# Moving context, mask, row-vector and weight requests behind the first key stacks in a four-block transformer kernel

### Which function is being tuned?

```python
ln_out = layernorm(hidden_states, ln1_s, ln1_b)
qkv = ln_out @ w_qkv + b_qkv
q, k, v = jnp.split(qkv, 3, axis=-1)
ctx = merge_heads(attention(split_heads(q), split_heads(k), split_heads(v), ltor_mask))
attn_out = ctx @ w_ao + b_ao
x = hidden_states + attn_out
ln_out = layernorm(x, ln2_s, ln2_b)
q = ln_out @ w_q + b_q
kv = encoder_states @ w_kv + b_kv          # encoder_states: the context
k, v = jnp.split(kv, 2, axis=-1)
ctx = merge_heads(attention(split_heads(q), split_heads(k), split_heads(v), cross_mask))
cross_out = ctx @ w_co + b_co
x = x + cross_out
```

### Which lines change?

SP runs the first bounce of a stream before it asks for the stream's cross masks, key mask, context and state. POOL asks for w_qkv alone at first; the other weights of the first place and the far part of the row vectors (`cbv` and behind) are asked for once the second stream's keys are split, and so are the reloads of round two that stood at n0. ScalarE asks only for the near part of the row vectors. POOL adds the bias row to the residual only behind the normalised rows (`ln_xn`). The lists of turns are not changed, nor is VectorE but for one wait.

```diff
 SP
             def batch(it, z):
                 b = it * STREAMS + z.s
-                yield "n0"
-                sp.dma_start(z.ctxT, arg["ctxT"][b].rearrange("(c p) t -> p c t", p=P)).then_inc(z.c_in.sem, 16)
+                yield from bounce(it, z, 0)
                 if it:
                     sp.wait_ge(z.out_ok.sem, z.out_ok.at(it - 1, 1))
                 sp.dma_start(c2(z.c_add), arg["cmask"][b].rearrange("(c p) t -> p c t", p=P)).then_inc(z.cm_in.sem, 16)
                 sp.dma_start(c2(z.c_mT), arg["cmaskT"][b].rearrange("(c p) t -> p c t", p=P)).then_inc(z.cm_in.sem, 16)
                 sp.dma_start(z.kmc[:, :], arg["kmaskT"][b]).then_inc(z.km_in.sem, 16)
+                sp.dma_start(z.ctxT, arg["ctxT"][b].rearrange("(c p) t -> p c t", p=P)).then_inc(z.c_in.sem, 16)
                 sp.dma_start(z.stb[:, :], arg["shift"][b]).then_inc(z.st_in.sem, 16)
                 sp.dma_start(z.s0b[:, :], arg["state0"][b]).then_inc(z.st_in.sem, 16)
-                yield from bounce(it, z, 0)
                 yield from bounce(it, z, 1)
 POOL
+            def load_head():
+                pool.dma_start(W["w_qkv"], arg["W_w_qkv"].rearrange("(c p) m -> p c m", p=P)).then_inc(w_head.sem, 16)
...
-            load_first("w_qkv")
-            pool.wait_ge(batches[1].x_in.sem, 16)
-            for n in PLACES[0][0][1:]:
-                load_first(n)
+            load_head()
...
                 yield "n0"
-                if last and it:
-                    replace(it - 1, 1, 0, "fr")
-                    replace(it - 1, 2, 0, "g")
                 pool.wait_ge(z.x_in.sem, z.x_in.at(it, 1))
                 power(it, z, 0)
+                yield "N0"
                 if it:
                     pool.wait_ge(z.out_ok.sem, z.out_ok.at(it - 1, 1))
                 pool.wait_ge(w_rows.sem, 16)
+                pool.wait_ge(z.ln_xn.sem, z.ln_xn.at(it, 1))
                 residual(z, "ao", 0, 1)
+                if last:
+                    pool.wait_ge(z.k_parts.sem, z.k_parts.at(it, 1))
+                    if it == 0:
+                        load(0, 0)
+                        pool.dma_start(rvec[:, NEAR:NRV], arg["rvec"][0, NEAR:NRV].partition_broadcast(P)
+                                       ).then_inc(w_rows2.sem, 16)
+                    else:
+                        replace(it - 1, 1, 0, "fr")
+                        replace(it - 1, 2, 0, "g")
                 yield "n1"
                 added(it, z, "ao")
                 power(it, z, 1)
+                yield "N1"
+                pool.wait_ge(z.ln_xn.sem, z.ln_xn.at(it, 2))
+                pool.wait_ge(w_rows2.sem, 16)
                 residual(z, "co", 1, 0)
...
                 power(it, z, 2)
+                yield "N2"
+                pool.wait_ge(z.ln_xn.sem, z.ln_xn.at(it, 3))
                 residual(z, "mo", 0, 1)
...
                 if last and it + 1 < ROUNDS:
                     replace(it, 0, 0, "no")
+                    load_head()
 TensorE
                 yield "q0"
-                weights(it, 0, 0)
+                pe.wait_ge(w_head.sem, w_head.at(it, 1))
                 feats(it, z, "sq", W["w_qkv"], 0, z.actT, after="ln0")
...
                 yield "o0"
+                weights(it, 0, 0)
                 tokens(it, z, "ao", z.actT, W["w_ao"], after="sa_c")
 ScalarE
-            act.dma_start(rvec[:, :], arg["rvec"][0].partition_broadcast(P)).then_inc(w_rows.sem, 16)
+            act.dma_start(rvec[:, 0:NEAR], arg["rvec"][0, 0:NEAR].partition_broadcast(P)).then_inc(w_rows.sem, 16)
 VectorE
                 yield "v1"
+                dve.wait_ge(w_rows2.sem, 16)
                 put_values(it, z, "cv", 1, 0, "cbv")
```

More of the change, by code:

```diff
@@ L195 @@
 NRV = sum(c for _, c in RV)
+NEAR = RV_AT["cbv"][0]
 WT = (("w_qkv", 2, 768), ("w_ao", 2, 256), ("w_q", 2, 256), ("w_kv", 2, 512), ("w_co", 2, 256),
@@ L536, in build @@
         w_first = Signal("w_first", 2, 16)
-        w_rows, w_const = Signal("w_rows", 1, 16), Signal("w_const", 3, 16)
+        w_rows, w_rows2, w_const = Signal("w_rows", 1, 16), Signal("w_rows2", 1, 16), Signal("w_const", 3, 16)
         w_smask = Signal("w_smask", 1, 16)
         w_keep = Signal("w_keep", 1, 16)
-        w_in = [[Signal(f"w_in{i}_{j}", len(u), 16) for j, u in enumerate(uses)] for i, uses in enumerate(PLACES)]
+        w_in = [[Signal(f"w_in{i}_{j}", len(u) - ("w_qkv" in u), 16) for j, u in enumerate(uses)]
+                for i, uses in enumerate(PLACES)]
+        w_head = Signal("w_head", 1, 16)
         set_pad = Signal("set_pad", 2)
@@ L671, in load @@
                 for n in PLACES[place][use]:
[L672 to L676, removed]
+                    if n != "w_qkv":
+                        pool.dma_start(W[n], arg["W_" + n].rearrange("(c p) m -> p c m", p=P)
+                                       ).then_inc(w_in[place][use].sem, 16)
+            def load_head():
+                pool.dma_start(W["w_qkv"], arg["W_w_qkv"].rearrange("(c p) m -> p c m", p=P)).then_inc(w_head.sem, 16)
             def load_late():
```

### Where does the old version spend its time?

How to read it: one execution, slowest core, us unless ns; L and a number is a source line. 1 busy time by engine, 2 the same in 40 slices (tenths; PEclk the granted TensorE clock), 3 DMA queues, 4 the chain that set the end, 5 groups by cost and what they waited for, 6 DMA issues and landing times.

```text
span 1309.8 us, 15659 instructions
## 1 busy us (share of the span) xinstructions
PE 985.1 (75%) x5560; PEld 615.9 (47%) x5560; DVE 851.4 (65%) x2468; ACT 415.8 (32%) x809; POOL 90.8 (7%) x115
## 2 busy tenths in 40 slices
PE   3587667788878577696765776978878886877786
PEld 2244423573457243475552443536714662446664
DVE  3977667429621778788669867772494128878775
ACT  1033113320762177321120330332207622861203
POOL 2001300120001100000020000001100020000000
PEclk9697758996899679898785986868959995897888
DMA  6601720067003500000074006000950042000000
GB/s 218 127 1 65 180 50 1 1 169 178 19 1 70 147 2 2 1 1 1 16 209 98 1 13 137 1 1 5 237 107 18 1 100 53 2 2 1 1 1 16
DMA packets 45117, 73.61 MB, mean 56 GB/s; under 512 B 5920, under 2 KB 36512, under 8 KB 42408
## 3 DMA queue, kind: packets, MB, share of 16 engines
q1 hardware_dynamic: 38752, 48.86, 17.3%
q0 software_dynamic: 6144, 22.29, 5.1%
q10 hardware_dynamic: 144, 1.47, 0.3%
HBM read 58.15 MB, written 14.25 MB: 55 GB/s over the span
## 4 chain that ended last, share of the span: by engine, by line
PE 45%; DVE 29%; issue 9%; ACT 9%; DMA 6%; SPq 1%; POOL 1%; DVEq 0%; POOLq 0%; ACTq 0%
PE psS L800 11%; PE psO L927 7%; DVE psS L1468 5%; PE psB L896 5%; ACT pt L1189 4%; PE psS L807 4%; PE psS L851 3%; PE psS L976 3%; PE psB L909 3%; DVE psB L1520 3%; DVE rmax L1468 2%; DVE stk L1697 2%; DVE psB L1524 2%; PE psS L828 2%; PE psB L912 2%
## 5 line engine op out<-in xcount | busy, mean ns | idle before, releaser
L1189 ACT ACTIVATE pt<-psB 128x512 f32<-128x512 f32 x320 | 185.9, 600 | 352.0 <-PE psB L912 263.3
L1468 DVE CUSTOM_DVE_ANT_0 psS<-psS,pm 128x256 f32<-128x256 f32 (+1 forms) x512 | 232.7, 525 | 42.3 <-PE psS L851 41.5
L851 PE MATMUL psS<-stk 96*128 96x256 bf16 (+1 forms) x640 | 180.7, 396 | 73.7 <-DVE rmax L1468 27.2
L896 PE MATMUL psB<-stk 98*128 98x256 bf16 (+1 forms) x768 | 153.5, 304 | 29.3 <-ACT psB L1201 10.6
L851 PEld LDWEIGHTS psS<-stk 96*128 96x128 bf16 x640 | 61.0, 114 | 179.3 <-DVE rmax L1468 114.9
L800 PE MATMUL psS<-actT,place 128*128 128x256 f32 x448 | 118.8, 420 | 27.9 <-issue 10.2
L927 PE MATMUL psO<-pt,pm 128*32 128x256 f32 x1536 | 114.9, 421 | 20.3 <-ACT oh L1207 15.0
L896 PEld LDWEIGHTS psB<-stk 98*128 98x128 bf16 (+1 forms) x768 | 69.3, 106 | 98.3 <-ACT pt L1189 26.2
L800 PEld LDWEIGHTS psS<-actT,place 128*128 128x128 f32 x448 | 91.8, 211 | 48.7 <-issue 24.0
L1416 DVE TENSOR_TENSOR res<-psS,res 128x512 f32<-128x512 f32 x24 | 16.6, 691 | 144.5 <-PE psS L807 66.1
L703 POOL TENSOR_TENSOR rstd<-veps,mhalf 128x2 f32<-128x2 f32 x28 | 20.0, 715 | 1094.8 <-DVE veps L1400 900.9
(11 more groups left out here) (191 smaller groups left out, 1448.6 us busy)
## 6 DMA issues: line engine op xcount, KB each, us to landing
scr_q<-stk SPq DMA_DIRECT2D x16, 384.0 KB, 3.0
stk<-scr_q SPq DMA_DIRECT2D x16, 384.0 KB
stk<-scr_q SPq DMA_DIRECT2D x16, 256.0 KB
place<-in_W_w POOLq DMA_DIRECT2D x4, 1024.0 KB, 7.6
place<-in_W_m POOLq DMA_DIRECT2D x4, 1024.0 KB, 6.5
stk<-scr_q SPq DMA_DIRECT2D x16, 128.0 KB
place<-in_W_w_qkv POOLq DMA_DIRECT2D x2, 768.0 KB, 5.8
scr_k0la<-stk SPq DMA_DIRECT2D x2, 768.0 KB, 6.5
```

The costliest lines, as they stand in the source:

```text
L851: mm = pe.matmul(t[:, j * keys:j * keys + keys], qs[0:rows, h0 + j, qc * P:qc * P + P], ks[0:rows, (h0 + j) // per, :], start=True, stop=True)
L896: mm = pe.matmul(t[:, j * S:j * S + S], ks[0:full_rows, hh // per, c * P:c * P + P], qs[0:full_rows, hh, :], start=(j == 0 and mode != "ad ...
L1189: act.activation(pt_tile(z, it, a, p, i // 4, i % 4), b_tile(z, it, a, p, i)[:, :], ACT.Exp, bias=bias).then_inc(p_full.sem, 1)
L1468: ins = dve.tensor_tensor_reduce(t, t, madd, 1.0, NEG, ALU.add, ALU.max, z.rmax[:, qc * 32 + h0 + j:qc * 32 + h0 + j + 1])
```

### What were the times without the change?

| what | value |
|---|---|
| time, median of 3 runs | 1314.9 us (1310.66 to 1319.76) |
| the profiled execution | 1311.57 us, span 1309.8 us |
| PE busy | 985.1 us (75% of the span) |
| DVE busy | 851.4 us (65%) |
| ACT busy | 415.8 us (32%) |
| POOL busy | 90.8 us (7%) |
| chain that ended last | PE 45%, DVE 29%, issue 9%, ACT 9%, DMA 6% |
| mean granted TensorE clock | 0.837 |
| DMA moved | 73.61 MB, mean 56 GB/s |

### Faster or slower?

Change in run time: +3.4%.

The changed kernel took 1356.8 us (1352.7 to 1359.44) against 1314.4 us for the kernel before: a ratio of 1.034, 95% interval 1.0308 to 1.0372 (the two medians alone give 1.032). It is slower by some 42 us. The profiled execution took 1352.7 us with a span of 1350.9 us, 41.1 us more than the 1309.8 us of before.

What follows compares the result with a forecast made beforehand. A chain beginning on TensorE and then running on VectorE was taken to set the end. Round one about +21 us, round two about +18, later weights +4: +43 us, 1358 us, range 1338 to 1374 us.

Steps and rivals of the forecast that it cites:

- where the loss arises: VectorE's mask steps wait for masks asked for behind the key bounce: 11 and 14 us in round one, 7 and 14 in two.
- the earlier first projection: Start of round one: with only w_qkv asked for, the first projection can start some 3.7 us earlier.
- the shorter wait for the output store: Round two: VectorE's 2.65 us wait for an output store lying among early loads should go.
- the contention: Later weights share the DMA engines with the second stream's bounce: +4 us over both rounds, an estimate.
- the additions moved on POOL: POOL's bias additions, now behind the normalised rows, were said to lie off the path; no time was given to them.
- The rival that fell: Rival posed with the experiments: later weights and row vectors, asked for at the second stream's key split, cause the loss; no chance given.

### Why the forecast held, and which of its terms were off

**The cause.** The change asks for a stream's cross masks only behind its key bounce (the write of its split keys to DRAM and the reading back as stacks), while VectorE's fixed list still has the mask steps of both streams ahead of every row maximum. VectorE stood idle for the masks 60.9 us in four mask steps, where the kernel before stood none. With the mask requests alone put back ahead of the bounce, and all else as changed, the kernel took 1313.3 us, a ratio of 1.000 to the kernel before; with the kernel before changed only in the order of SyncE's requests (masks, context and state behind the bounce), it took 1353.8 us, 3.05% slower. Both directions point to the same part.

**Right: where the loss arises.** The prediction followed VectorE's list and said that both streams' mask steps would wait, in both rounds. The traces show four stands, 10.1 and 22.1 us in round one and 8.9 and 19.7 us in round two, against forecasts of 11 and 14, 7 and 14 us.

**Right: the small gains.** It put the earlier first projection at 3.7 us and the shorter wait for the output store at 2.65 us. The projection came 4.65 us earlier, and the lag of the second stream's norm in round two fell by 2.8 us (28.04 us at the norm before it; 25.28 us at this one, 700.71 against 675.43 us).

**Off: the contention.** The prediction gave 4 us to the later weights that run beside the second stream's bounce. With these loads held back until that stream's masks had landed, the changed kernel took 1343.9 in place of 1356.8 us, so the term is 13 us. In round one the second stream's key write of 384 KB took 12.9 us beside them and 5.8 us without them. Without them the four stands came to 45.1 us, where the forecast stands sum to 46 us: in the sum the stands were sized well, though in round two each was off (10.5 and 10.1 us against 7 and 14 us). The Trainium skill, page "DMA: Bandwidth & Descriptors", section "Issuing engines are not separate DMA queues", says that DMAs of SyncE, ScalarE and GpSimd run on the same 16 DMA engines and interleave whichever engine started them; the 12.9 against 5.8 us agree.

**Off: a return that was not in the sum.** The stands less the gains came to 52.1 us at the first maximum of round two, where the forecast sum had 43 us. By the end 11.0 us had come back, which no step of the prediction held; so an undersized term and a missing one nearly cancelled, and the time of 1356.8 us lies closer to the forecast 1358 us than the terms deserve. The traces point to the rest of the change and not to the masks: with SyncE's order alone changed, the lag behind the kernel before was 45.6 us at that maximum and 45.1 us at the end, while with the whole change but the later weights held back it fell from 35.7 to 29.2 us (one execution each).

One piece is a term that the prediction put at nothing, when it laid the additions moved on POOL off the path. Where POOL's addition had run beside VectorE's normalisation, the pair of normalising instructions took 1.67 us; with the addition behind it, 0.73 us. All 48 of these instructions were busy 26.7 us in the kernel before and 17.6 us in the changed one. Two of the pairs lie in the cross-attention of round two, about 2 us of the 11.0 us, an estimate.

Another piece goes with TensorE's clock. In the one stretch that gave back most, 97.83 us before and 92.94 us after, the same 428 matmuls ran at a granted clock of 0.82 in place of 0.74. With the masks put back the stretch took 94.75 us at 0.78, with the later weights held back 96.85 us at 0.74, and with the masks late alone, the additions as before, 95.61 us at 0.80. With the additions moved, as without, it is shorter at the higher clock; at 0.74 the two differ by 0.98 us, about the normalisation's gain. Why the clock differed there is open, as is the rest of the 11.0 us; no run isolates them.

**The rival that fell.** That the later weights, and not the masks, made the loss would have left the kernel with its masks put back above 1335 us. It took 1313.3 us, although its second key write still took 12.8 us. In round one VectorE worked on the first stream's maxima meanwhile and stood only 5.5 us for the second stream's stacks, about what the earlier start had won (first maximum at 44.45 in place of 48.69 us); in round two it stood 9.1 us for them. So what the rest of the change had won by its early start it lost again to its own later weights. Whether the masks put back and the weights held back together would beat the kernel before was not run.

### What carries over to other kernels?

Before a request is moved back, look up in the consumer's own order who waits for it first: an engine with a fixed list stands at the first step that lacks its data, and a second stream does not fill the gap unless its work stands ahead in that list. A load behind a bounce pays for every DMA ahead of it: for the first stream of round one a key write of 5.8 us and then 7.9 us from the stacks' request to the mask step that the landing released. The Trainium skill, page "DMA: Bandwidth & Descriptors", section "Rules for kernel authors", advises to issue a DMA early and to wait on its semaphore late; the two kernels that differ only in the place of the masks, 1313.3 and 1356.8 us, agree.

### What did the runs show of the hardware?

Holding back bulk loads until the critical queue is done was worth more here than starting them early (1343.9 against 1356.8 us). A key write of 384 KB took 12.9 us with four weights and the far row vectors (2,464 KB) beside it, 5.8 us behind the query stacks of its own queue, and in round two, with those stacks asked for some 5 us earlier, 2.8 us (asked for at 725.54 us, the stacks behind it at 728.36 us). The masks behind the key stacks then took 15.0 us to land beside POOL's reloads, against 6.3 us in the same place of the kernel that held its loads back.

VectorE's pair of normalising instructions (128x256 float32 each) took 1.67 us where POOL's addition on 128x512 float32 values started 0.07 us ahead of it, and 0.73 us where the addition came behind it.
